# Attention output of an AdaLN block: one float32 product against three passes of rounded high and low parts

### What is the reference?

```python
    h = layernorm(x) * (1 + ca) + sa
    # attention: 4 batches of 1024 rows, width 256, 32 heads
    q, k, v = h @ Wq.T + bq, h @ Wk.T + bk, h @ Wv.T + bv
    k = causal_conv(k, ssm_k_kernel) + ssm_k_D * k
    kv = k[:, :, None] * v[:, None]
    y = causal_conv(kv, ssm_kernel) + kv * D
    y = (q * y).sum(axis=1)
    x = x + ga * (y @ Wo.T + bo)
    h = layernorm(x) * (1 + cb) + sb
    x = x + gb * ffn(h)      # router, top 2 of 8 experts, relu(h @ W1[e]) @ W2[e]
```

### What does the change do?

The turned rows are copied to SBUF rounded (`yT_high`), and VectorE subtracts that copy from the bank to get `yT_low`. The gated weights move to columns of `qkv` that are free by then; ScalarE rounds them (`wo_high`) and GpSimd subtracts (`wo_low`). TensorE then makes three passes for each tile and half of the width. A bank of turned rows comes free after VectorE's subtraction, no longer after ScalarE's copy.

```diff
-        yT = region(IT, 2048).rearrange("p (c t) -> p c t", c=DC)
+        yT_high = arena_r[:, IT:IT + 2048].rearrange("p (c t) -> p c t", c=DC)
+        yT_low = arena_r[:, T0:T0 + 2048].rearrange("p (c t) -> p c t", c=DC)
...
+        wo_gated = [tile_view[:, 2:4, b, 2 * D:3 * D] for b in range(B)]
+        wo_low = [qkv_r[:, b:2 * B:B, 2 * D:3 * D] for b in range(B)]
...
+            for b in range(B):
+                pool.wait_ge(wo_high_ready, b + 1)
+                nc.gpsimd.tensor_tensor(wo_low[b], wo_gated[b], wo_high[:, b].bitcast(F32), ALU.subtract).then_inc(wo_low_ready, 1)
             pool.wait_ge(mod_d_in, 16 * B)
...
+            for b in range(B):
+                act.wait_ge(wo_ready, b + 1)
+                copy(wo_high[:, b], wo_gated[b]).then_inc(wo_high_ready, 1)
             y_turned(0)
...
+            def y_low(b):
+
+                for g in range(4):
+                    dve.wait_ge(yT_ready, 4 * b + g + 1)
+                    if b >= 1 and g == 0:
+                        dve.wait_ge(attn_psum, b)
+                    half = slice((g % 2) * BANK, (g % 2 + 1) * BANK)
+                    tt(yT_low[:, g // 2, half], ps[:, g % 2], yT_high[:, g // 2, half].bitcast(F32), ALU.subtract).then_inc(yT_low_ready, 1)
 
             def residual(b):
...
                 last.then_inc(var2_ready, 1)
+                if b in (1, 2):
+                    y_low(b + 1)
                 dve.wait_ge(std2_ready, b + 1)
...
+            y_low(0)
             add_bias(0)
             add_bias(1)
+            y_low(1)
             residual(0)
             residual(1)
...
                     if g >= 2:
-                        pe.wait_ge(yT_ready, 4 * b + g - 1)
+                        pe.wait_ge(yT_low_ready, 4 * b + g - 1)
...
             def attention_out(b):
-                pe.wait_ge(yT_ready, 4 * b + 4)
-                pe.wait_ge(wo_ready, b + 1)
+                pe.wait_ge(yT_low_ready, 4 * b + 4)
+                pe.wait_ge(wo_low_ready, b + 1)
...
+                y_parts, wo_parts = (yT_high, yT_low), (wo_high[:, b], wo_low[b])
                 for tb in range(TB):
                     for cc in range(DC):
-                        last = mm(ps[:, 4 + tb // 2, (tb % 2) * D:(tb % 2 + 1) * D], yT[:, cc, tb * P:(tb + 1) * P],
-                                  wo_gated[:, b, cc, :], start=cc == 0, stop=cc == DC - 1)
+                        for i, (a, x) in enumerate(PASSES):
+                            last = mm(ps[:, 4 + tb // 2, (tb % 2) * D:(tb % 2 + 1) * D], y_parts[a][:, cc, tb * P:(tb + 1) * P],
+                                      wo_parts[x][:, cc, :], start=cc == 0 and i == 0, stop=cc == DC - 1 and i == 2)
                 last.then_inc(attn_psum, 1)
```

More of the change, by code:

```diff
@@ L194, in adaln_block @@
         x_again = [region(FT + 2048 * i, 2048).rearrange("p (t d) -> p t d", t=TB) for i in range(2)]
-        yT = region(IT, 2048).rearrange("p (c t) -> p c t", c=DC)
+        yT_high = arena_r[:, IT:IT + 2048].rearrange("p (c t) -> p c t", c=DC)
+        yT_low = arena_r[:, T0:T0 + 2048].rearrange("p (c t) -> p c t", c=DC)
         h2T = [region(start, 2048).rearrange("p (c t) -> p c t", c=DC) for start in (R1, R1 + 2048, IT + 2048, IT)]
-        wo_gated = region(KK0, 4 * DC * D).rearrange("p (b c n) -> p b c n", b=B, c=DC)
+        wo_high = nc.alloc_sbuf_tensor_at("wo_high", [P, B, DC, D], F32R, offset=arena_at + 4 * KK0)
         bo_gated = region(T0 + 3072, B * D).rearrange("p (b n) -> p b n", b=B)
@@ L313, in adaln_block @@
         ones_ready = sem("ones_ready")
+        wo_high_ready, wo_low_ready, yT_low_ready = sem("wo_high_ready"), sem("wo_low_ready"), sem("yT_low_ready")
         cand_ready, signs_ready = sem("cand_ready"), sem("signs_ready")
@@ L750, in y_turned @@
                     act.wait_ge(yT_psum, 4 * b + g + 1)
-                    copy(yT[:, g // 2, (g % 2) * BANK:(g % 2 + 1) * BANK], ps[:, g % 2]).then_inc(yT_ready, 1)
+                    copy(yT_high[:, g // 2, (g % 2) * BANK:(g % 2 + 1) * BANK], ps[:, g % 2]).then_inc(yT_ready, 1)
             def normalize(b):
@@ L1103, in _ @@
             for b in range(B):
-                tt(wo_gated[:, b], woT, mod_d[:, b, 0:1, :].to_broadcast([P, DC, D]), ALU.mult).then_inc(wo_ready, 1)
+                tt(wo_gated[b], woT, mod_d[:, b, 0:1, :].to_broadcast([P, DC, D]), ALU.mult).then_inc(wo_ready, 1)
             gate_and_sum(HEADS - 1, 1)
```

### Where does the old version spend its time?

The page is one execution under the profiler, slowest core; times in us unless marked ns, Lnnn a source line. Parts: engine busy times, 40 slices in busy tenths (PEclk is TensorE's granted clock), DMA queues, the critical chain, the costliest instruction groups (busy, mean ns, idle before and its releaser), DMA issues.

```text
span 1185.9 us, 16918 instructions
## 1 busy us (share of the span) xinstructions
PE 1115.9 (94%) x5771; PEld 968.2 (82%) x5771; DVE 806.5 (68%) x1474; ACT 430.6 (36%) x818; POOL 571.7 (48%) x427
## 2 busy tenths in 40 slices
PE   8999999999999999999995469999999999999996
PEld 5877888888888888887884358989898989999896
DVE  5578999589999999999567865444444444444443
ACT  5321222333233333332555512534444444444332
POOL 3201000377777777774340232666575657575722
PEclk9999999999999999999885558999999999999999
DMA  7110022442011110102432232653535444433322
GB/s 272 36 36 12 14 51 45 143 122 90 25 31 33 33 33 33 33 22 72 142 125 96 74 90 44 192 128 80 135 88 129 97 118 103 111 54 80 65 33 27
DMA packets 73841, 93.37 MB, mean 79 GB/s; under 512 B 5780, under 2 KB 61844, under 8 KB 73800
## 3 DMA queue, kind: packets, MB, share of 16 engines
q1 hardware_dynamic: 55784, 60.97, 16.6%
q0 software_dynamic: 18016, 31.86, 13.8%
HBM read 65.31 MB, written 23.31 MB: 75 GB/s over the span
## 4 chain that ended last, share of the span: by engine, by line
PE 76%; issue 12%; DVE 5%; ACT 3%; POOL 2%; DMA 1%; SPq 0%; DVEq 0%; POOLq 0%; ACTq 0%
PE ps L1518 28%; PE ps L1673 19%; PE ps L1689 12%; PE ps L1690 6%; PE ps L1429 3%; PE ps L1546 2%; PE ps L1652 2%; DVE arena_rounded L864 1%; ACT ps L810 1%; POOL hT_low L577 1%; PE ps L1569 1%; ACT qkv L759 1%; DMA arena<-in_w_qkv 1%; PE ps L1394 1%; PE ps L1450 1%
## 5 line engine op out<-in xcount | busy, mean ns | idle before, releaser
L1673 PE MATMUL ps<-arena_rounded,w_high 128*128 128x384 f32 (+1 forms) x768 | 212.3, 357 | 2.1 <-DVE arena_rounded L864 2.1
L591 POOL TENSOR_TENSOR kv_low<-arena,kv_high 128x512 fp32r<-128x512 f32 x128 | 185.7, 1481 | 41.2 <-ACT kv_high L657 41.2
L1518 PE MATMUL ps<-kv_high,toep_high 128*128 128x512 f32 (+1 forms) x512 | 193.1, 377 | 1.1 <-POOL kv_low L591 1.1
L1518 PE MATMUL ps<-kv_low,toep_high 128*128 128x512 f32 (+1 forms) x512 | 193.2, 377 | 0.0
L1518 PE MATMUL ps<-kv_high,toep_low 128*128 128x512 f32 (+1 forms) x512 | 192.4, 376 | 0.0
L1332 DVE SCALAR_TENSOR_TENSOR hidden_low<-ps,hidden_high 128x384 fp32r<-128x384 f32 (+1 forms) x192 | 115.6, 602 | 101.4 <-ACT hidden_high L833 101.1
L615 POOL DMA_INDIRECT out<-arena x80 | 126.2, 1578 | 107.3 <-DVE arena L864 99.9
L1673 PEld LDWEIGHTS ps<-arena_rounded,w_high 128*128 128x128 f32 x768 | 141.5, 191 | 13.3 <-issue 2.5
L833 ACT ACTIVATE hidden_high<-ps 128x384 fp32r<-128x384 f32 (+1 forms) x192 | 101.3, 528 | 128.1 <-PE ps L1673 128.1
L864 DVE TENSOR_TENSOR arena<-qkv 128x512 f32 (+1 forms) x128 | 133.4, 1099 | 5.9 <-DMA qkv<-arena 5.7
L1673 PE MATMUL ps<-arena_rounded,w_low 128*128 128x384 f32 (+1 forms) x384 | 137.3, 357 | 0.0
(11 more groups left out here) (213 smaller groups left out, 2023.5 us busy)
## 6 DMA issues: line engine op xcount, KB each, us to landing
arena<-ssm_scratch SPq DMA_DIRECT2D x32, 320.0 KB, 3.2
qkv<-in_w SPq DMA_DIRECT2D x16, 512.0 KB, 5.0
qkv<-in_w SPq DMA_DIRECT2D x8, 1024.0 KB, 8.9
arena<-in_u SPq DMA_DIRECT2D x7, 1024.0 KB, 6.3
row_scratch<-qkv SPq DMA_DIRECT2D x4, 1056.0 KB, 4.7
qkv<-arena SPq DMA_DIRECT2D x32, 128.0 KB, 2.4
row_scratch<-arena SPq DMA_DIRECT2D x4, 1024.0 KB, 6.4
out<-qkv SPq DMA_DIRECT2D x4, 1024.0 KB, 9.5
```

Of the source, the lines that this page charges most:

```text
L591: nc.gpsimd.tensor_tensor(kv_parts[s][1][:, quarter], kv_flat[s][:, quarter], kv_parts[s][0][:, quarter].bitcast(F32), ALU.subtract).then_ ...
L1518: last = mm(ps[:, 4 * s + g, (lo - 2 * g) * B * 64:BANK], toep_parts[s][a][:, o * P:(o + 1) * P], kv_parts[s][x][:, src], start=n == 0 and ...
L1673: last = mm(ps[:, f % 4, 0:width], w1_parts[q][a][:, dc * F + f * P:dc * F + (f + 1) * P], xeT_parts[x][dc][:, 0:width], start=dc == 0 and ...
```

### How fast was the old version?

| | before |
|---|---|
| device time, median of 3 | 1184.23 us (1183.21 to 1185.89) |
| profiled execution, time and span | 1188.42 us, 1185.9 us |
| PE busy over the span | 1115.9 us (94%) |
| DVE / ACT / POOL busy | 806.5 / 430.6 / 571.7 us |
| granted PE clock, 570 to 580 us | 1.00 |
| granted PE clock, 580 to 620 us, in steps of 10 us | 0.82, 0.84, 0.84, 0.82 |
| DVE busy, 570 to 620 us, in steps of 10 us | 5.83, 8.22, 2.11, 7.99, 8.54 us |

### Did it help?

Change in run time: +1.4%.

| | before | after |
|---|---|---|
| device time, median of 4 | 1185.06 us (1183.21 to 1185.95) | 1201.24 us (1200.36 to 1202.32) |
| ratio | | 1.0138 (1.0126 to 1.0151) |
| profiled execution, time and span | 1188.42, 1185.9 us | 1200.36, 1198.5 us |
| threshold search's first turn on PE begins at | 643.79 us | 657.25 us |
| the four products, batches 0 to 3 | 7.2, 7.2, 8.5, 10.0 us | 7.2, 8.6, 7.4, 8.1 us |

The change made the kernel 16 us slower. The traces place 13.5 us of that (657.25 - 643.79) ahead of the threshold search; the last sum of the heads ends at the same 560.5 us in both. The two profiled spans differ by 12.6 us; that of before belongs to an execution 3 us above its median, which is why the medians lie further apart than the traces.

A forecast was written before the change was run, and what follows sets the result against it. After the last head, TensorE was to set the pace only while multiplying, handovers between engines otherwise. Waits added by subtractions, less the products' savings, summed to about +4.6 us: 1188.6 us predicted, range 1184.5 to 1192.5.

The forecast's parts named there:

- The saving in the products: After the last head, 48 rounded passes replace 32 float32 passes per batch: 1.4 us less, 1.7 in batches 2 and 3, 6.2 in all.
- The clock as a fixed property of a stretch: Products of batches 2 and 3 were priced at the earlier granted clock of 0.82 to 0.84, saving about 1.7 us each.
- The routers: Small matmuls behind each normalization: taken as unchanged in length; batch 2's subtractions only start the router about 1 us later.
- The waits: VectorE's four subtractions per batch add about 1.3 us in batch 0, 4.4 in batch 1, 1 in batch 2, 2.6 in batch 3.
- The sum: Added waits less product savings over the four batches after the last head: about +4.6 us.
- The weights' low parts were to cost nothing: Low parts of the gated weights, made during the last heads, should be done before they are needed: no cost.
- The way to the other side: Full clock in batches 2 and 3: products 5.8 us each, saving 5 us larger, 1183.8 us; chance of a faster kernel 0.10.

### Why was the prediction wrong: the waits were sized, the clock was not?

The forecast was slower, 1188.6 us (1184.5 to 1192.5); measured were 1201.24. The direction held and the range did not.

**The main cause.** VectorE's sixteen subtractions stand between ScalarE's copy of the turned (transposed) rows and all that follows, and TensorE waits for them. With the subtractions and their waits taken out, and the same number of passes, the kernel took 1183.66 us beside 1184.67 before; with them left in and the old float32 product put back, 1207.4; the changed kernel took 1201.24. Their cost has two parts. TensorE's waits at turns and products grew from 3.5 to 14.2 us. And its clock fell to 1.2 GHz around those waits, so that part of the passes and the routers of batches 0 and 1 ran at half speed: with matmuls of no use put into the waits, and every wait kept, the kernel took 1191.35 us, 9.9 us less than the changed one. No run tells apart what the subtractions' own time cost, what their place in VectorE's order, and what the longer hold on the banks of turned rows.

**The saving in the products.** The prediction took 5.8 us for each of batches 0 and 1, and about 7 and 8.4 us for batches 2 and 3: 6.2 us won in all, of which its sum used 4.8 (batch 1's 1.4 is not in it). This step failed, and with it the one on the routers below, both for the clock. The products took 7.24, 8.59, 7.42 and 8.11 us, 31.4 us against 32.9 before: 1.5 us won. Batches 2 and 3 won 1.1 and 1.8, near the 1.7 forecast for each; batch 0 won nothing and batch 1 lost 1.4. The price of a pass was right, 0.12 us at the full clock; but at the low level three passes took 0.64 us in place of 0.36, and batches 0 and 1, which had run at a granted 1.00 before, now began at 0.50.

**The clock as a fixed property of a stretch.** The prediction carried the granted clock of before over into the new schedule, though the change itself put idle time ahead of each product. Its 0.82 to 0.84 for batches 2 and 3 were means over 10 us, which hide two levels: in the kernel before, batch 2's product ran at 0.50 until about 593 us and at 1.00 from 594 on. Before, TensorE showed 0.83 and 0.74 us of waiting ahead of batch 0's product and 0.25 and 0.69 ahead of batch 1's, and the clock stayed at 1.00; after, it was idle for nearly 4 us ahead of batch 1's, and the clock went to 0.50. The Trainium skill, "TensorE: Matmul & The Clock Gate", section "What's actually happening", puts it so: "the default state is throttled, and activity releases the throttle." The trace agrees: from 578 to 582 us the clock was 0.50 behind the idle waits, and 1.00 in the same stretch where the waits were filled.

**The routers.** The routers, the small matmuls behind each normalization, were taken as unchanged. Those of batches 0 and 1 went from 5.3 and 3.9 to 6.6 us each, 4.1 us more on the chain, for they follow turns of rows that waited 2.9 us for the subtraction, and run at 0.50. With the waits filled they took 3.47 and 4.56 us.

**The waits.** The prediction added about 1.3 us in batch 0, 4.4 in batch 1, 1 in batch 2 and 2.6 in batch 3: 9.3 in all. At turns and products TensorE waited 2.1, 3.7, 2.4 and 2.3 us longer. Together that is the 10.7 us above, up to rounding; only batch 2's share was far off. The order of the events was right too: batch 1's subtractions stand ahead of batch 0's residual (the addition of the input to the product), which began 4.4 us after its product had ended (575.41 - 571.03).

**The sum.** The prediction's was 9.3 - 4.8, about +4.6 us (on its 1184.23 that gives 1188.8, where it put down 1188.6). In its place stand waits +10.7, products -1.5, routers +4.1 and the turns of the rows +1.2 (9.9 us for 8.7, in part at the low clock): +14.5 us. Of the 10 us between the two sums the routers make 4.1, the products 3.3, the waits 1.4 and the turns 1.2. From TensorE's first turn of the rows to the search, the kernel before took 85.04 us and the changed one 99.45; that turn came 1 us earlier in the changed trace, hence 14.4 here and 13.5 between the traces. With the waits filled the search began 4.2 us later than before. That this is close to +4.6 is in part luck, for in that kernel the clock still fell in batches 0 and 3, and the routers of batches 0 and 1 became 1.1 us shorter than before, which the prediction had not reckoned with.

**The weights' low parts were to cost nothing.** They were ready in time, as predicted, but one of VectorE's four multiplications by the gate took 1.79 us instead of 0.68, beside GpSimd's first subtraction. VectorE bounds the last heads there. In the kernel without VectorE's subtractions, which has the same slow multiplication, TensorE waited 1.77 us ahead of batch 0's third quarter of rows, against 0.83 before. So this step probably cost about 1 us; no run shows it alone.

**The way to the other side.** The prediction named as the strongest way to a faster kernel a clock held at its full rate in batches 2 and 3, for 1183.8 us. By its own terms that saves about 3.7 us more (8.67 and 10.08 down to 5.8 each, less the 3.4 already counted) and not 5. The clock moved the other way in batches 0 and 1: the prediction had seen that a shifted schedule can move the clock, and only looked at it from one side.

**What stays open.** Batch 0's product began at 0.50 in the changed kernel, and the clock fell to that within half a microsecond of its start without the subtractions, and with the waits filled as well. TensorE's waits ahead of it were 2.29 and 1.41 us in the first, 1.77 and 0.74 in the second, and 0.49 and 1.41 in the third, where 0.83 and 0.74 before had left the clock at 1.00. No run tells what decides there. What each batch's subtractions cost apart from the others is read from the trace alone.

### What carries over to other kernels?

A faster matmul in a chain of small handovers is worth only what the handovers leave: even with no subtraction at all the three passes gained nothing clear of the scatter, for batch 1's saving fell behind a normalization and part of batch 3's behind a busy VectorE. When a change puts waits ahead of TensorE's work, price that work at 1.2 GHz too, and what follows it (here the routers): filling the waits gave back 9.9 us, and the waits had grown by 10.7. Ask of a new operation between two engines not how long it takes but which buffer it keeps, and which engine's queue it stands in: here 0.7 us operations grew to gaps of 2.9 and 3.7 us, because they stood behind statistics or ahead of a residual in VectorE's order.

### What did the runs show of the hardware that was not expected?

Matmuls without any use paid for themselves: 47 of them, kept inside existing waits, made the kernel 9.9 us faster, although in batch 2 the chain of waits runs through them.

The clock also falls while TensorE shows no idle time. In the kernel before, it went from 1.00 to 0.50 in the middle of batch 0's router, which ran back to back (window, length, PE busy us, PEclk, DMA share, GB/s):

```profile
584.00:586.00 2.00, 2.00 (x20) 1.00 0.89 251
586.00:588.00 2.00, 2.00 (x13) 0.58 0.91 286
588.00:590.00 2.00, 2.00 (x11) 0.50 1.09 384
```

The last short wait of TensorE, at the turns, lay some 3 us back (583.78 us). With the waits filled, it fell the same way inside the router of batch 1, at 611.9 us. So a full busy share in a row is no sign that the clock is up; the granted clock has to be read beside it.

VectorE and GpSimd get in each other's way. The four multiplications of the weights, 128 by 512 each and SBUF to SBUF, took 2.49 us before and 3.59 after. Three of them took 0.68 us, and the last, begun at 553.0, took 1.79 (they overlap a little), while GpSimd's subtractions ran from 552.58 us on (VectorE's row, kernel after; the kernel before had no GpSimd work then):

```profile
551.15 3.59 DVE L875 TENSOR_TENSOR qkv<-arena 128x512 f32<-128x512 f32 x4
```

The Trainium skill, "SBUF — State Buffer", section "Who interferes with whom", says that a VectorE instruction with two SBUF inputs contends with a GpSimd instruction that reads SBUF, and that the order of issue decides which one blocks. The trace agrees: the operation that grew by 1.1 us began 0.4 us behind GpSimd's. Another pair shows both orders, VectorE's sum of input and bias beside a GpSimd operation that takes 1.27 us when alone. In the kernel before VectorE came first:

```profile
586.43 2.29 DVE L864 TENSOR_TENSOR arena<-arena 128x2048 f32<-128x2048 f32 x1
586.46 3.39 POOL L626 TENSOR_TENSOR qkv<-qkv,arena 128x512 f32<-128x512 f32 x1
```

In the changed kernel GpSimd's, of 1.26 us, began first, at 595.72, and VectorE's took a microsecond longer:

```profile
595.80 3.33 DVE L875 TENSOR_TENSOR arena<-arena 128x2048 f32<-128x2048 f32 x1
```

No run took the GpSimd work away to show it alone.
